# The mix of the attention loop as three products of rounded parts at the end of a step

### What does this kernel compute?

```python
o_lin = gla_scan(softmax(q), softmax(k), v, log_sigmoid(k) / 16)  # decayed linear attention
y = sliding_window_attn(rope(q), rope(k), v)                     # window of 64 tokens
o_ = 0.5 * y + 0.5 * o_lin
o_ = o_.astype(jnp.bfloat16).astype(jnp.float32)
o = o_.transpose(0, 2, 1, 3).reshape(b, n, H * D) @ Wo
```

### Which lines change?

The sum of the weights stays in PSUM. ScalarE rounds it to pT_hi, VectorE subtracts that from the sum to pT_lo; ScalarE and GpSimd do the same with the values of the step. The mix is then three float32r products instead of one float32 product. TensorE issues it behind the linear scores, at the end of a pass, and ScalarE evicts it behind its other work of the pass (in a pass with n modulo 4 equal to 3 ahead of the first decay's exponential). Queries and keys share one buffer for the rotation, the sum of the rotated keys moves to the pass that rotates them, and the values are kept in a ring of five units of two sequences instead of twelve sequences. Some semaphores are merged.

```diff
-VR = 3
+VR = 5
...
         def mix(n):
-            pe.wait_ge(pT_ok, n + 1)
-            pe.wait_ge(v_ok, n // 2 + 1)
-            pe.matmul(PO[:, :], v[:, n % (VR * HALF), :], pT[:, :], start=True, stop=True).then_inc(o_ps, 1)
+            pe.wait_ge(pT_lo_ok, n + 1)
+            pe.wait_ge(v_lo_ok, n + 1)
+            pe.matmul(PO[:, :], v_hi[:, n % 2, :], pT_hi[:, :], start=True, stop=False)
+            pe.matmul(PO[:, :], v_hi[:, n % 2, :], pT_lo[:, :], start=False, stop=False)
+            pe.matmul(PO[:, :], v_lo[:, n % 2, :], pT_hi[:, :], start=False, stop=True).then_inc(o_ps, 1)
...
             if steps(n, 1):
                 scores(n - 1)
-            if steps(n, 2):
-                mix(n - 2)
...
             if steps(n, 1):
                 linear_scores(n - 1)
+            if steps(n, 2):
+                mix(n - 2)
             if w == 3 and m_turn is not None:
                 decays(m_turn, 0)
...
-            if pair == 0 and m >= VR:
-                act.wait_ge(o_ps, HALF * (m - VR + 1))
-            at_v = HALF * (m % VR) + 2 * pair
+            if 2 * m + pair >= VR:
+                act.wait_ge(v_lo_ok, 2 * (2 * m + pair - VR + 1))
+            at_v = 2 * ((2 * m + pair) % VR)
...
+        def hi_p(n):
+            act.wait_ge(pT_ok, n + 1)
+            if n:
+                act.wait_ge(o_ps, n)
+            act.activation(pT_hi[:, :], PO[:, :], ACT.Copy).then_inc(pT_hi_ok, 1)
+
+        def hi_v(n):
+            act.wait_ge(v_ok, n // 2 + 1)
+            if n >= 2:
+                act.wait_ge(o_ps, n - 1)
+            act.activation(v_hi[:, n % 2, :], v[:, n % (VR * 2), :], ACT.Copy).then_inc(v_hi_ok, 1)
...
             if steps(n, 0):
                 exp_q(n)
+            if steps(n, 2):
+                hi_p(n - 2)
...
-            if steps(n, 2):
-                copy_o(n - 2)
...
             if steps(n, 1):
                 exp_s(n - 1)
-            if steps(n, 2):
-                widen(n - 2)
+                hi_v(n - 1)
             for u in units[1:]:
                 hi(u)
-            if w == 3:
-                if m_turn is not None:
-                    exp_dec(m_turn, 0)
-                m = quad(n, 5)
-                if m is not None and m >= 1:
-                    gate_abs(m)
-                    gate_exp(m)
...
             if w in (1, 2) and m_kv is not None:
                 copy_kv(m_kv, w - 1)
+            if steps(n, 2):
+                copy_o(n - 2)
+                widen(n - 2)
+            if w == 3:
+                if m_turn is not None:
+                    exp_dec(m_turn, 0)
+                m = quad(n, 5)
+                if m is not None and m >= 1:
+                    gate_abs(m)
+                    gate_exp(m)
...
-            dve.tensor_tensor(pT[:, :], PO[:, :], lT[:, :], ALU.add).then_inc(pT_ok, 1)
+            dve.tensor_tensor(PO[:, :], PO[:, :], lT[:, :], ALU.add).then_inc(pT_ok, 1)
+
+        def lo_p(n):
+            dve.wait_ge(pT_hi_ok, n + 1)
+            if n:
+                dve.wait_ge(o_ps, n)
+            dve.tensor_tensor(pT_lo[:, :], PO[:, :], pT_hi[:, :].bitcast(F32), ALU.subtract).then_inc(pT_lo_ok, 1)
...
             if steps(n, 0):
                 recip_q(n)
+            if steps(n, 2):
+                lo_p(n - 2)
             if steps(n, 1):
                 softmax_s(n - 1)
...
+        def lo_v(n):
+            pool.wait_ge(v_hi_ok, n + 1)
+            if n >= 2:
+                pool.wait_ge(o_ps, n - 1)
+            pool.tensor_tensor(v_lo[:, n % 2, :], v[:, n % (VR * 2), :], v_hi[:, n % 2, :].bitcast(F32),
+                               ALU.subtract).then_inc(v_lo_ok, 1)
...
             if steps(n, 1):
                 normalise_p(n - 1)
+                lo_v(n - 1)
...
                     rotate_k_sin(m)
+                    rotate_k_add(m)
```

### What does the profiler show before the change?

The page is one execution under the profiler, slowest core; times in us unless marked ns, Lnnn a source line. Parts: engine busy times, 40 slices in busy tenths (PEclk is TensorE's granted clock), DMA queues, the critical chain, the costliest instruction groups (busy, mean ns, idle before and its releaser), DMA issues. The chain is left out here.

```text
span 858.7 us, 15560 instructions
## 1 busy us (share of the span) xinstructions
PE 828.0 (96%) x5032; PEld 683.5 (80%) x5032; DVE 654.8 (76%) x1284; ACT 521.3 (61%) x1376; POOL 561.1 (65%) x563
## 2 busy tenths in 40 slices
PE   6899999999999999999999999999999998899998
PEld 5888888888888888888888888888887874356666
DVE  7777777778777877787778777867777889888874
ACT  4656575657565656565656565656566544777672
POOL 4748676768585858586767676767677662655551
PEclk9999999999999999999999999999999999999999
DMA  9320011001100110011001100110001000000001
GB/s 285 108 87 26 26 37 37 26 25 38 39 26 25 38 38 26 26 37 38 25 25 39 37 26 25 40 36 25 27 25 38 14 0 1 1 1 14 25 15 48
DMA packets 26928, 31.69 MB, mean 37 GB/s; under 512 B 2640, under 2 KB 15440, under 8 KB 26848
## 3 DMA queue, kind: packets, MB, share of 16 engines
q1 hardware_dynamic: 26848, 30.69, 11.8%
HBM read 28.59 MB, written 2.10 MB: 36 GB/s over the span
## 5 line engine op out<-in xcount | busy, mean ns | idle before, releaser
L1896 POOL TENSOR_TENSOR qr<-qs,cst 128x512 f32<-128x512 f32 x64 | 83.1, 1299 | 144.3 <-ACT qs L1111 144.3
L1111 ACT ACTIVATE qs<-bank 128x512 f32<-128x512 f32 x64 | 38.3, 599 | 119.1 <-PE bank L604 119.1
L602 PE MATMUL bank<-wq_hi,hT_hi 128*128 128x512 f32 x256 | 109.7, 429 | 0.0
L1119 ACT ACTIVATE eq<-qs,qmx 128x128 f32<-128x128 f32 x256 | 99.8, 399 | 14.1 <-DVE qmx L1510 14.1
L671 PE MATMUL bank<-wo_hi,oF 128*128 128x512 f32 x256 | 104.0, 406 | 0.0
L604 PE MATMUL bank<-wq_hi,hT_lo 128*128 128x512 f32 x256 | 100.8, 394 | 0.0
L672 PE MATMUL bank<-wo_lo,oF 128*128 128x512 f32 x256 | 100.6, 393 | 0.0
L603 PE MATMUL bank<-wq_lo,hT_hi 128*128 128x512 f32 x256 | 99.9, 390 | 0.0
L1510 DVE TENSOR_REDUCE qmx<-qs 128x4 f32<-128x512 f32 x64 | 43.8, 684 | 72.6 <-ACT qs L1111 72.5
L1889 POOL TENSOR_TENSOR qswap<-qs,cst 128x256 f32<-128x256 f32 x128 | 91.7, 738 | 0.0
L563 PE MATMUL bank<-wkv_hi,hT_hi 128*128 128x256 f32 x256 | 86.7, 338 | 2.1 <-DVE hT_lo L1460 1.1
(11 more groups left out here) (232 smaller groups left out, 2325.0 us busy)
## 6 DMA issues: line engine op xcount, KB each, us to landing
raw<-in_Wq SPq DMA_DIRECT2D x32, 256.0 KB, 2.8
raw<-in_Wo SPq DMA_DIRECT2D x32, 256.0 KB, 2.7
xs<-in_x SPq DMA_DIRECT2D x8, 256.0 KB, 5.9
raw<-in_Wk SPq DMA_DIRECT2D x16, 128.0 KB, 2.4
raw<-in_Wv SPq DMA_DIRECT2D x16, 128.0 KB, 2.7
ctx_sb<-in_ctxT SPq DMA_DIRECT2D x4, 512.0 KB, 8.3
out_x<-fin SPq DMA_DIRECT2D x7, 256.0 KB, 2.0
raw<-in_AT SPq DMA_DIRECT2D x4, 256.0 KB, 2.6
```

Source lines behind the costliest of these rows:

```text
L602: pe.matmul(Qp[:, :], hi[c], wq_hi[k % 2][:, c, :], start=(c == 0), stop=False)
L1119: op = act.activation(eq[:, g, :], qs[:, g, :], ACT.Exp, bias=qmx[:, g:g + 1], accum_out=qsm[:, g:g + 1])
L1896: pool.tensor_tensor(qr[:, :, :], qs[:, :, :], table(K_COS, GRP), ALU.mult).then_inc(qrope_a, 1)
```

### How fast was the old version?

| | |
|---|---|
| median time | 862.0 us |
| time of the profiled execution | 860.61 us |
| its span | 858.7 us |
| granted clock of TensorE | 0.996 |
| TensorE busy | 828.0 us, 96% |
| VectorE busy | 654.8 us, 76% |
| ScalarE busy | 521.3 us, 61% |
| GpSimd busy | 561.1 us, 65% |

### What did the forecast say?

TensorE was taken to bound the attention loop. Three waits of together 3.4 us in four steps make 51 us in 15 groups, less 11 saved: 40, taken as 34 for overlap, so 896 us, range 872 to 914.

### Faster or slower?

Slower: a run takes 9.5% more time than it did.

The changed kernel takes 944.2 us (median of four runs, 941.85 to 944.24) where the kernel before takes 861.9: a ratio of 1.095, 95% interval 1.093 to 1.097. The forecast was 896 us with a range of 872 to 914: the direction was right, and the loss is 82 us where 34 were forecast.

What follows compares the result with a forecast made beforehand.

Steps and rivals of the forecast that it cites:

- three products instead of the plain mix: TensorE's mix: three products of rounded parts take 0.71 us instead of 0.89, saving 0.18 us a step, 11 us in 64 steps.
- wait for the first decay's exponential: First decay of a group: later softmax, value copy and mix eviction now stand ahead on ScalarE, 1.5 us more, 15 times.
- wait for the third decay's exponential: Third decay: rounding copy stands ahead of its exponential and the mix no longer covers the time, about 0.8 us, 15 times.
- wait for the eviction behind the gate's rounding: Next transposes want the mix's bank at 398.51, but eviction behind gate rounding and copies ends near 399.6: 1.1 us, 15 times.
- overlap of the waits: Across the attention loop, late-starting steps let other engines catch up, so the added 40 us was taken as 34.
- The wait bites in three places: In each four steps TensorE waits at third decay, first decay and mix eviction: together 3.4 us, 51 us in 15 groups.
- a small operation: Rounding the values: two small operations listed among the added work, given no separate size.

### Why the direction was right and the size wrong

The measured loss is 82 us, 81 of them in the attention loop, and its main cause is waiting of TensorE at four places in each group of four passes. ScalarE stands directly in front of all four. Counted from one matmul start to the next, less the distance of the same neighbours without a wait, these waits are 83 us, and the kernel before has none of them. Three edits that leave all the added work in the kernel gave back 59.9 of the 82 us together: one more unit in the ring of the values, the eviction of the mix ahead of the gate, and the exponentials of the decays ahead of the softmax and of the rounding copy.

What each step of the forecast was worth in the loop, in us:

| step | forecast | measured |
|---|---|---|
| three products instead of the plain mix | -11 | -6 |
| wait for the first decay's exponential | +22 | +21 |
| wait for the third decay's exponential | +12 | +13 |
| wait for the eviction behind the gate's rounding | +17 | +26 |
| wait for the copy of the values (ring of five) | 0 | +23 |
| waits for the low part of the weights, and the rest | 0 | +4 |
| overlap of the waits | -6 | not seen |
| sum | +34 | +81 |

**What bounds the kernel.** The forecast said that TensorE bounds the loop and that only its own work and its waits count. That held: the other engines got 29 to 48 us more work each, none became full, and the loss follows TensorE's waits.

**What is saved: too large in the forecast.** It had 0.18 us a pass, 11 us. The three products hold TensorE 0.78 us, not 0.71, since the first one takes 0.32 from its start to the next; against 0.89 for the plain product that is 0.11 us or 7 us in 64 passes. Over the whole loop, all but the waits became 6 us shorter.

**"The wait bites in three places": this step failed, as there are four.** The forecast put the ring at nothing, without a word on it. The values of a unit may be overwritten only when their low parts are made, and GpSimd makes them behind the normalisation of the softmax, late in the pass. With five units the copy of the new values waits 1.61 us for that in the group read here, and the key transposes of TensorE wait for the copy. With six units and nothing else of the schedule changed the kernel took 918.8 us instead of 944.2. This one omission is 25 of the 48 us that were missing.

**The first decay's exponential.** Forecast 1.5 us more. The matmul that waits for it starts 1.63 us behind the one before it, where in the kernel before it started 0.23 behind: 1.40 more, right, and for the named reason, the softmax, the value rounding and the eviction queue ahead of it on ScalarE. One reading of the forecast was off without harm: the 0.23 us for which the weight load stood idle in the kernel before was no late release, as the matmuls there start at their usual distance.

**The third decay's exponential.** Forecast 0.8 us more, measured 0.9 in the mean: 0.7 in nine groups, and 1.2 in the six where the rounding of a weight stands behind the new rounding copy. That step was right. Moving both exponentials to the front gave 925.4 us, 18.9 less; new waits behind them, above all 7.1 us of the weight loads for the normalised queries, kept part of the rest.

**The eviction behind the gate's rounding.** Forecast 1.1 us, measured 1.74 in the group read here: this term was mis-sized. The forecast left the gate's rounding where the trace of before had it, 0.64 us before TensorE wanted the bank (397.87, and 398.51, where the last projection starts too). In the kernel after, the last projection starts at 394.62 and the rounding only at 394.79, so it comes some 0.8 us later against TensorE than before. VectorE makes the gate, and the new subtraction of 0.68 us stands ahead of it in its program; besides, the low part of a weight just ahead of the gate takes 0.94 us there instead of 0.68. That the lateness comes with the rounding is shown by a kernel with the plain mix and only the new places: there the gate's rounding starts 0.63 us ahead of the last projection (369.27 and 369.90), and the loss is 0.94 us (1.18 less the usual 0.24), near the forecast. How the 0.8 us divide between the two causes wasn't tried. Moving the eviction ahead of the gate gave 929.2 us, 15.0 less, and uncovered 12.2 us of waiting for the copy of the values behind the same gate.

**"Some of these waits will overlap": not borne out.** The forecast took 6 us off for that. The three edits singly gave 59.3 us and together 59.9, so between the waits no sharing shows. But under two of the waits slack lies hidden: a shorter wait stands behind the long one, and an edit gives less than the wait that it removes.

**Order or added work?** Both, and they can be told apart. The new places alone, with the plain product, took 892.8 us, 31 more than before. The rounding alone, in the old places and with six units, took 917.1: there TensorE waits 57.5 us for the low part of the weights. Both with six units took 918.8. The place at the end hides the chain of the rounding, and the rounding makes each wait of that place longer (38.0 us of idle weight loads instead of 18.4 for the decays, 29.0 instead of 17.8 for the eviction). The loss is thus 31 us from the places, 26 more from the rounding in them, 25 from the ring. To the rounding are counted here the smaller parts of the change (the rotation's shared buffer, the moved sum of the rotated keys, the merged semaphores), which no run has apart.

The rival that the added work had become the limit, suggested by a last chain with 41% GpSimd, doesn't hold for the large waits: they went without returning. With all three edits in, 22 us stay. They are new or uncovered waits, 14 us for the copy of the values behind the gate and 6 for the normalised queries of GpSimd; no run took these away.

The Trainium skill, on its page Perfetto Trace Analysis, section Optimization Strategy, says that a gap which repeats on the engine that should be saturated can mean too little buffer room for the next tile. Here the trace agrees for one of the four repeating gaps, the 26.6 us of idle weight loads that a sixth unit took away; the other three went when instructions on ScalarE changed their order.

### What carries over to other kernels?

When an operation moves to the end of a pass, list for every engine what now stands behind it in program order, and compare the time at which TensorE wants each result with the time at which that engine can reach it. A smaller ring is a wait: ask which operation frees a place, and when in the pass that operation comes. If an extra link of a chain delays one engine by 0.68 us, carry the delay through to every later result of that engine, not only to the next one.

### What did the runs show of the hardware?

GpSimd needs 0.82 us on the mean for the subtraction of 128x128 that makes the low part of the values, as long as the 0.83 of its 128x384 product. The forecast called it a small operation; 64 of them are 52 us. In this view the columns are shortest, median and longest time in ns.

```profile
L1947 POOL TENSOR_TENSOR v_lo<-v,v_hi x64: 456/904/928, 58.1 to 795.0; 128x128 fp32r<-128x128 f32 x64
```

The long time goes with what VectorE does. In this trace 50 of the 64 start while VectorE is making the low part of a weight (a subtraction of 128x512), and all of these take 0.90 to 0.93 us; the other 14 take 0.46 to 0.51. With the mix in its old place 27 of the 64 start ahead of such a subtraction of VectorE instead of behind its start, and take 0.46 to 0.47. VectorE is slower then too: 0.94 us in the 15 of its subtractions that meet this one operation of GpSimd alone, 0.68 to 0.69 in the five that meet none.

A float32 product shows as two records, but the plain mix held TensorE 0.89 us, nearly four times the 0.23 of one rounded product of the same shape.

The idle time of weight loads overstates what TensorE loses: 38.1, 28.9 and 26.6 us of it stood for 34, 26 and 23 us between the starts of the matmuls.
